# Nine unused products at the head of the experts' block

**Trace summary.** The page is one execution under the profiler, slowest core; times in us unless marked ns, Lnnn a source line. Parts: engine busy times, 40 slices in busy tenths (PEclk is TensorE's granted clock), DMA queues, the critical chain, the costliest instruction groups (busy, mean ns, idle before and its releaser), DMA issues. The chain is left out here.

```text
span 790.1 us, 16311 instructions
## 1 busy us (share of the span) xinstructions
PE 719.0 (91%) x5475; PEld 680.8 (86%) x5476; DVE 544.0 (69%) x1082; ACT 391.2 (50%) x549; POOL 306.2 (39%) x413
## 2 busy tenths in 40 slices
PE   6999999999999999999999830699999999999993
PEld 6999999999999999999999820478888888888883
DVE  4778886876777657867776775556766766767662
ACT  5969766446455635776546443023333334334331
POOL 4000000000000000325588771237687777877863
PEclk9999999999999999999999955589999999999998
DMA  9999998657875748776887699114444444444432
GB/s 324 400 415 419 416 417 342 223 214 277 324 255 178 260 186 328 264 263 228 228 171 168 166 267 202 33 36 76 73 67 77 69 67 73 74 68 75 71 58 34
DMA packets 52520, 155.80 MB, mean 197 GB/s; under 512 B 7056, under 2 KB 32784, under 8 KB 39920
## 3 DMA queue, kind: packets, MB, share of 16 engines
q1 hardware_dynamic: 35776, 134.79, 49.1%
q0 software_dynamic: 15600, 19.21, 15.0%
q10 hardware_dynamic: 1088, 1.05, 0.5%
HBM read 137.01 MB, written 18.01 MB: 196 GB/s over the span
## 5 line engine op out<-in xcount | busy, mean ns | idle before, releaser
L1327 PE MATMUL ps_prod<-w1r,w2r 128*128 128x256 f32 x1472 | 270.1, 284 | 1.9 <-DVE w1l L997 1.7
L1327 PEld LDWEIGHTS ps_prod<-w1r,w2r 128*128 128x128 f32 x1472 | 231.1, 192 | 2.3 <-DVE w2r L972 2.1
L1327 PE MATMUL ps_prod<-w1l,w2r 128*128 128x256 f32 x736 | 208.2, 283 | 0.0
L972 DVE TENSOR_TENSOR w2r<-raw,w2r 128x2048 fp32r<-128x2048 f32 x53 | 121.4, 2290 | 78.1 <-ACT w2r L795 78.1
L795 ACT ACTIVATE w2r<-raw 128x2048 fp32r<-128x2048 f32 x53 | 101.5, 1914 | 123.9 <-PE ps_prod L1327 80.8
L1327 PEld LDWEIGHTS ps_prod<-w1l,w2r 128*128 128x128 f32 x736 | 141.2, 192 | 0.0
L1585 POOL DMA_INDIRECT out<-yo,dst x71 | 112.8, 1588 | 37.6 <-ACT yo L1614 31.0
L1327 PE MATMUL ps_x<-w1r,w2r 128*128 128x256 f32 x576 | 105.7, 284 | 2.4 <-DVE w1l L997 1.6
L1609 ACT ACTIVATE hr<-ps_ht 128x512 fp32r<-128x512 f32 x71 | 42.4, 597 | 117.9 <-PE ps_ht L1700 117.9
L1327 PEld LDWEIGHTS ps_x<-w1r,w2r 128*128 128x128 f32 x576 | 90.5, 192 | 2.7 <-issue 1.8
L1628 DVE TENSOR_TENSOR h<-ps_h,b1a 128x512 f32<-128x512 f32 x71 | 77.7, 1095 | 20.5 <-PE ps_h L1669 20.1
(11 more groups left out here) (217 smaller groups left out, 1354.5 us busy)
## 6 DMA issues: line engine op xcount, KB each, us to landing
raw<-adj_in SPq DMA_DIRECT2D x53, 1024.0 KB, 8.4
raw<-adj_rows_in SPq DMA_DIRECT2D x20, 1024.0 KB, 11.2
spare_r<-adj_rows_in SPq DMA_DIRECT2D x9, 1024.0 KB, 8.6
spare_l<-adj_in SPq DMA_DIRECT2D x7, 1024.0 KB, 9.5
spare_l<-adj_rows_in SPq DMA_DIRECT2D x6, 1024.0 KB, 13.0
ring_end<-w_in SPq DMA_DIRECT2D x9, 512.0 KB, 12.4
acc<-x_in SPq DMA_DIRECT2D x8, 512.0 KB, 11.8
spare_r<-adj_in SPq DMA_DIRECT2D x4, 1024.0 KB, 11.0
```

The lines of the kernel that those rows point to most:

```text
L972: dve.tensor_tensor(al[:, b.n % 2, :, :], ring(b.slot), ar[:, b.n % 2, :, :].bitcast(F32), ALU.subtract).then_inc(a_low, 1)
L1327: last = pe.matmul(halves[b.group.half][:, i, :], lhs, rhs, start=(b.first and sub == 0 and i % 2 == 0 and q == 0), stop=(b.closes and sub ...
```

**Starting point.**

| | before |
|---|---|
| time, median of 3 (us) | 793.74 |
| lowest to highest (us) | 792.78 to 794.36 |
| profiled execution: time / span (us) | 791.89 / 790.1 |
| TensorE products busy (us, share) | 719.0, 91% |
| VectorE busy | 544.0, 69% |
| ScalarE busy | 391.2, 50% |
| GpSimd busy | 306.2, 39% |
| mean granted clock of TensorE | 0.952 |

**Task.**

```python
x = x + gnn(layernorm(x), adj, w)          # elu((D^-1/2 (adj + I) D^-1/2 @ x) @ w)
# then x = x + ffn(layernorm(x)):
logits = x @ gate_w + gate_b
topk_vals, topk_idx = top_k(logits, 2)
weights = scatter(softmax(topk_vals))
h = relu(x @ w1[e] + b1[e])                # 256 -> 512, each expert e
expert_out = h @ w2[e] + b2[e]             # 512 -> 256
return sum_e expert_out * weights[e]
```

**Patch.** At the head of TensorE's part of the block, before its first stage, nine products of 128 rows by 512 columns are made from `w1r`, which is in SBUF by then. They write the second half of `ps_h`, which slot 1 overwrites later, and nobody reads them. They wait for nothing and signal nothing.

```diff
     AHEAD = 2
+
+    IDLE = 9
...
     @block.tensor
     def _(pe):
         ident = consts[:, at["ident"]]
+
+        def keep_busy():
+
+            for n in range(IDLE):
+                pe.matmul(ps_h[:, 1, :], weights.w1r[:, 0, 0, 0:P], weights.w1r[:, 0, 0, :], start=True, stop=True)
...
+        keep_busy()
         stages(pe, stage)
```

**Effect.** The kernel now needs 0.52% less time.

With the nine products the kernel takes 791.3 us (median of 20 executions, 787.31 to 796.38) against 795.4 us before (median of 20, 792.59 to 799.97). The ratio is 0.9948, 95% interval 0.9928 to 0.9968: faster by 0.5%, or some 4.1 us (2.5 to 5.7 us). Executions of one kernel differ by more than that, so the single profiled executions are read here stage by stage, not by their totals.

A forecast was written before the change was run, and what follows sets the result against it. TensorE was taken to bound the kernel from 510.94 us on; 3.8 us less 0.7 us delay gives 3.1 us gain, 790.6 us. With only the delay in some executions, the median forecast was 791.2 us, range 789.6 to 794.8.

The forecast's parts named there:

- TensorE was idle there and bounds what follows: Experts' block: TensorE idle from 505.78 to 509.24 us, later busy 10.00 of 10 us, so time won early carries through.
- The delay of the first transposes, forecast at 0.7 us: Block's first transposes: nine products take 3.84 us from about 506.1 us, so the transposes come 0.7 us late.
- The shrinking of 8.2 us of work by 3.8 us: TensorE work between 510.94 and 520.4 us: if the clock rises near 510 us, 8.2 us shrink by 3.8 us.
- Whether 4.4 us of unbroken work is enough: Block's start, about 506.1 to 510.5 us: unbroken TensorE work expected to raise the clock early in over half the executions.
- The way to the other side, no early rise and 794.5 us: First stages: 4.4 us too short, pause restarts it, clock rises as before, start 0.7 us late: 794.5 us; no separate chance.

**Why the prediction was right, and where its sizes were off.**

**The cause.** The kernel is 4.1 us faster because TensorE's clock rises about 10 us earlier at the head of the experts' block. Before, it rose from 1.2 to 2.4 GHz 18.05 us after the start of the routing's last products, behind slot 1's first products; with the nine products it rose after 6.2, 7.3 and 7.3 us in three profiled executions, while they were under way (508.6 to 509.6 us on the time line of before, where the forecast had it near 510). The time from the routing's last products to slot 2's first fell from 19.31 us to 15.60, 15.90 and 15.91 us, 3.4 to 3.7 us, and the rest of the kernel stayed at 268 to 269 us. With nine products of only 16 columns at the same place the rise came after 16.3 us and the ratio was 0.9991 (0.9963 to 1.0020), so it is neither the instructions' presence nor the layout of the program. The 3.4 to 3.7 us are most of the 4.1 us, and the rest is within the interval. They rest on one profile of the kernel before: the kernel with the short products, which is not shown to be faster than it, had 18.48 us for the same way, against which the gain would be 2.6 to 2.9 us. The mean granted clock points the same way (median 0.956 over 20 executions; 0.952 over 28 of the kernel before, not run beside them), but it counts falls elsewhere too, and time in which TensorE waits, and so gives no price.

**TensorE was idle there and bounds what follows: right.** The prediction held that time won in the first slots carries to the end, since TensorE is busy 10.00 of 10 us in the steady part. It is so after the change too: from slot 2's first products to the end it took 268.4 us before, and 268.6, 269.0 and 269.0 us in the three profiles after.

**The delay of the first transposes, forecast at 0.7 us: over-sized.** Measured are 0.1 us in the first profile and 0.5 us in the other two (6.97 and 7.36 us after the routing's last products, before 6.88). Two things were off: the products began 3.45 us after that point, 505.8 us on the old time line and not 506.1; and in the first profile the clock rose 0.8 us before their end, so that the transposes began 3.52 us behind the first of the nine, where 3.84 us was reckoned. In the other two the clock rose only 0.3 us before their end, and it was 3.91 us. At the lower level the size itself was right: six products of the trace before took 2.56 us, 0.427 us each. The Trainium skill, "TensorE: Matmul & The Clock Gate", section "Back-to-back issue gap", has N / 1.2 ns from one start to the next at the lower level, which makes 427 ns for 512 columns; the trace agrees.

**The shrinking of 8.2 us of work by 3.8 us: right.** The sum took the ratio of a group of products at the two levels, 2.56 to 1.39 us, for all work at the lower level. From slot 0's first products to slot 2's it was 10.73 us and became 7.17 us, 3.6 us less. From the start of slot 0's transposes to its first products it was another 0.2 us less, a gain that the sum didn't have. Less the 0.1 us of delay, this is the 3.7 us of the first profile.

**Whether 4.4 us of unbroken work is enough: under-rated.** The prediction saw that before the rise came 5.3 us into unbroken work, while 2.94 us of slot 0's products behind a pause had not brought it, and discounted the gain of 3.1 us to 2.5 us for executions in which the rise stays away. In three profiles of three it came, 2.8, 3.8 and 3.8 us after the first product. This discount of 0.6 us, and a delay over-sized by 0.2 to 0.6 us, are what the forecast gain lacks against the 3.4 to 3.7 us at the head. The measured 4.1 us (2.5 to 5.7) has the forecast 2.5 us at its lower end. That the forecast 791.2 us and the measured 791.3 us agree to 0.1 us is luck: the forecast started from 793.74 us over three executions, and over twenty the time before was 795.4 us.

**The way to the other side, no early rise and 794.5 us: not seen with nine, but with other products in their place.** With two plain fp32 products, with TensorE recorded busy for 3.75 us, the rise came 8.8 us after the first and the ratio was 1.0006 (0.9963 to 1.0048). With five products of 512 columns it came 8.5 us after the first, ratio 0.9981 (0.9955 to 1.0007). With sixteen it came 5.4 us after the first, later than nine would have lasted. So that nine suffice in every execution is not shown. The Trainium skill, on the same page, section "What's actually happening", says that how many products run at the lower level varies from run to run for one kernel; the 2.8, 3.8 and 3.8 us from the first product to the rise in the three profiles with nine agree.

**More is not better.** Sixteen also bring the early rise (median clock 0.956), but hold the first transposes up by 2.8 us. The time from the routing's last products to slot 2's was 18.26 us, 2.4 to 2.7 us more than with nine, and the ratio 0.9992 (0.9959 to 1.0025).

**What to carry to other kernels.**

Where TensorE waits for data at the lower clock ahead of a stage that it bounds, idle time can be spent on unused products to bring the rise forward; the worth is the work that would have run at the lower level, less its time at the higher, and it is kept only if TensorE stays the bound. Fill little more than the wait: here nine products (3.8 us) over a wait of 3.4 us gave 4 us, and seven more cost 2.4 to 2.7 us of the gain at the head. Profile the kernel before in several executions too: with one profile of it, the head's length before is known less well than after. Read the granted clock in fine stretches and judge by many executions, as the moment of the rise moves from one to the next.

**What the runs showed of the hardware that was not expected.**

Plain fp32 products kept TensorE recorded busy for 3.75 us, and the clock stayed at 0.50 until 8.8 us after the first; nine fp32r products of about that length were followed by the rise in 2.8 to 3.8 us. In the kernel before, the routing's plain fp32 products kept TensorE recorded busy for 5.37 us without a gap, and the clock stayed at 0.50 for another 21.7 us.

The clock also falls within the graph layer, in stretches where TensorE is recorded wholly busy, and not in each execution. The stretches of the profile after:

```profile
88.00:90.00 2.00, 1.18 (x11) 1.10 (x11) 2.00 (x2) 2.00 (x2) 0.00 (x0) 1.00 0.99 406
90.60:93.90 3.30, 3.30 (x18) 3.30 (x17) 1.41 (x6) 2.29 (x8) 0.00 (x0) 0.50 1.03 427
94.00:96.00 2.00, 2.00 (x18) 2.00 (x18) 1.25 (x8) 0.00 (x0) 0.00 (x0) 1.00 1.02 422
```

Before, in the same place:

```profile
88.00:90.00 2.00, 1.96 (x16) 1.96 (x17) 2.00 (x1) 2.00 (x5) 0.00 (x0) 1.00 1.04 418
90.00:94.00 4.00, 4.00 (x35) 4.00 (x35) 1.92 (x12) 1.90 (x7) 0.00 (x0) 1.00 1.01 418
```

Ahead of the fall TensorE was busy for 1.18 of 2.0 us, where in the execution without it it was busy for 1.96 of 2.0 us. In the timeline of the profile after, three products of 256 columns (L1327) take 0.64 us in the fall (91.42 to 92.06 us) and 0.36 us behind it (94.35 to 94.71 us), so the 3.3 us cost some 1.4 us. Such falls can be part of why executions of one kernel lie up to 9 us apart here (787.31 to 796.38 us after), though the runs don't show how large a part.
